# Edge logits in four column bands, a reordered start of the loads, and twelve first passes instead of eight

## The diff under test

Three things change. The logits of batch j of either group go to rows 32j to 32j+31 of the bank, by a matmul of 32 stationary columns; the two groups add into the same four bands, each with its heads in 4 of the 32 columns, so a batch's logits are rows of a tile of 128 partitions, 32 of them used. The scans, the exponential and the transposes then work on 128 rows, and the division picks out the used columns, one product for each group. The early weights move from ScalarE's queue to the sync queue, between the halves of `xT`, which now lie apart in HBM; the constants, with `a` and `b1` as columns, take their place in ScalarE's queue. The first passes on the array are 12.

```diff
-WARM_UP = 8
+WARM_UP = 12
+STRIP = 32
-        a_pad = sb("a_pad", [P, B * (BH + HEADS)])
+        a_pad = sb("a_pad", [P, G, STRIP])
-        fmax, bmax, diff, ex, fsum, total = [sb(n, [BH, E]) for n in
+        fmax, bmax, diff, ex, fsum, total = [sb(n, [P, E]) for n in
-        inv_total = sb("inv_total", [P, EC, BH])
-        attT = sb("attT", [P, EC, BH])
+        inv_total = sb("inv_total", [P, EC, GRP, G * HEADS])
+        attT = sb("attT", [P, EC, G, GH])
...
             for g in range(G):
-                sp.dma_start(xT[:, g * GRP:(g + 1) * GRP, :], xt[:, g * GRP:(g + 1) * GRP, :]).then_inc(s_xt[g], 16)
-            sp.dma_start(cst[:], const).then_inc(S["s_const"], 16)
+                sp.dma_start(xT[:, g * GRP:(g + 1) * GRP, :], xt[g]).then_inc(s_xt[g], 16)
+                if g == 0:
+                    sp.dma_start(we[:], early).then_inc(S["s_early"], 16)
...
-                for b in range(g * GRP, (g + 1) * GRP):
+                for j in range(GRP):
+                    b = g * GRP + j
                     if b % 2 == 0:
                         pe.wait_ge(S["l_ok"], b // 2 + 1)
-                    mm(logits, a_pad[:, b * BH:(b + 1) * BH], l_s[:, b // 2, (b % 2) * E:(b % 2 + 1) * E],
-                       start=b == 0, stop=False)
+                    mm(ps[STRIP * j:STRIP * (j + 1), 0, 0:E], a_pad[:, g, :],
+                       l_s[:, b // 2, (b % 2) * E:(b % 2 + 1) * E], start=g == 0, stop=False, skip_group_check=True)
-            mm(logits, ones[:, 0:BH], log_pick[:], start=False, stop=True).then_inc(S["logit_mm"], 1)
+            mm(ps[:, 0, 0:E], ones[:], log_pick[:], start=False, stop=True, skip_group_check=True).then_inc(S["logit_mm"], 1)
...
-                    at = (k * EC + c) * BH
-                    m = nc.tensor.transpose(ps[:, 0, at:at + BH], t[:, c * P:(c + 1) * P], ident[0:BH, 0:BH])
+                    at = (k * EC + c) * P
+                    m = nc.tensor.transpose(ps[:, 0, at:at + P], t[:, c * P:(c + 1) * P], ident[:])
...
             act.dma_start(wq[:], w_q).then_inc(S["s_wq"], 16)
-            act.dma_start(we[:], early).then_inc(S["s_early"], 16)
+            act.dma_start(cst[:], const).then_inc(S["s_const"], 16)
...
-            done(v.reciprocal(inv_total[:].rearrange("p c r -> p (c r)"), ps[:, 0, EC * BH:2 * EC * BH]))
-            done(v.tensor_tensor(attT[:].rearrange("p c r -> p (c r)"), ps[:, 0, 0:EC * BH],
-                                 inv_total[:].rearrange("p c r -> p (c r)"), ALU.mult))
+            ex_t, total_t = [ps[:, 0, k * E:(k + 1) * E].rearrange("p (c j r) -> p c j r", c=EC, j=GRP)
+                             [:, :, :, 0:G * HEADS] for k in range(2)]
+            done(v.reciprocal(inv_total[:], total_t))
+            for g in range(G):
+                own_heads = slice(g * HEADS, (g + 1) * HEADS)
+                m = v.tensor_tensor(attT[:, :, g, :].rearrange("p c (j h) -> p c j h", j=GRP),
+                                    ex_t[:, :, :, own_heads], inv_total[:, :, :, own_heads], ALU.mult)
+            done(m)
```

More of the change, by code:

```diff
@@ L47, in build @@
     EC = E // P
-    BH = B * HEADS
     DH = P // HEADS
@@ L84, in build @@
         wq = sb("wq", [P, P])
[L85 to L88, removed]
+        we = sb("we", [P, 4 * P])
+        wval, adj, adjT, wout = (we[:, k * P:(k + 1) * P] for k in range(4))
+        wl = sb("wl", [P, 11 * P])
         (wg0, wg1, w1l, w1n, w2l, w2n, wqT, wkT, wvT, wo, adjT_plain) = (wl[:, k * P:(k + 1) * P] for k in range(11))
-        b1_col = wl[:, 11 * P:11 * P + 1]
         lw = sb_early("lw", [P, 2 * SKIPS - 1, 4, P])
@@ L93, in build @@
         rb = sb("rb", [P, 3, P])
-        cst = sb("cst", [P, 4])
-        m_hi2, m_lo2, m_hi1, m_lo1 = (cst[:, k:k + 1] for k in range(4))
+        cst = sb("cst", [P, 6])
+        m_hi2, m_lo2, m_hi1, m_lo1, a_col, b1_col = (cst[:, k:k + 1] for k in range(6))
         ident = sb("ident", [P, P])
@@ L438, in _ @@
                     values(0)
-            logits = ps[0:BH, 0, 0:E]
             def scores(g):
-                for b in range(g * GRP, (g + 1) * GRP):
+                for j in range(GRP):
+                    b = g * GRP + j
                     if b % 2 == 0:
                         pe.wait_ge(S["l_ok"], b // 2 + 1)
-                    mm(logits, a_pad[:, b * BH:(b + 1) * BH], l_s[:, b // 2, (b % 2) * E:(b % 2 + 1) * E],
-                       start=b == 0, stop=False)
-            pe.wait_ge(S["apad_ok"], 1)
+                    mm(ps[STRIP * j:STRIP * (j + 1), 0, 0:E], a_pad[:, g, :],
+                       l_s[:, b // 2, (b % 2) * E:(b % 2 + 1) * E], start=g == 0, stop=False, skip_group_check=True)
+            pe.wait_ge(S["apad_ok"], G)
             scores(0)
@@ L897, in _ @@
             m.then_inc(S["swide_ok"], 1)
-            dve.wait_ge(S["s_early"], 16)
+            dve.wait_ge(S["s_const"], 16)
             dve.wait_ge(S["heads_ok"], 3)
             done(v.tensor_scalar(a_heads[:], head_of[:], a_col, None, ALU.mult))
-            v.tensor_copy(a_pad[:].rearrange("p (b k) -> p b k", b=B)[:, :, 0:HEADS],
-                          a_heads[:].rearrange("p (o h) -> p o h", o=1).broadcast_to([P, B, HEADS]))\
-                .then_inc(S["apad_ok"], 1)
+            for g in range(G):
+                v.tensor_copy(a_pad[:, g, g * HEADS:(g + 1) * HEADS], a_heads[:]).then_inc(S["apad_ok"], 1)
             dve.wait_ge(S["sorted_ok"], 1)
@@ L929, in _ @@
             dve.wait_ge(S["logit_mm"], 1)
-            logits = ps[0:BH, 0, 0:E]
-            done(v.tensor_tensor_scan(fmax[:], reset[0:BH, 0:E], logits, 0.0, ALU.add, ALU.max))
-            done(v.tensor_tensor_scan(bmax[:, ::-1], reset[0:BH, 1:E + 1][:, ::-1], fmax[:, ::-1], 0.0,
+            logits = ps[:, 0, 0:E]
+            done(v.tensor_tensor_scan(fmax[:], reset[:, 0:E], logits, 0.0, ALU.add, ALU.max))
+            done(v.tensor_tensor_scan(bmax[:, ::-1], reset[:, 1:E + 1][:, ::-1], fmax[:, ::-1], 0.0,
                                       ALU.add, ALU.max))
@@ L935, in _ @@
             dve.wait_ge(S["exp_ok"], 1)
-            done(v.tensor_tensor_scan(fsum[:], same[0:BH, 0:E], ex[:], 0.0, ALU.mult, ALU.add))
-            done(v.tensor_tensor(fsum[:], fsum[:], last[0:BH, :], ALU.mult))
-            v.tensor_tensor_scan(total[:, ::-1], same[0:BH, 1:E + 1][:, ::-1], fsum[:, ::-1], 0.0,
+            done(v.tensor_tensor_scan(fsum[:], same[:, 0:E], ex[:], 0.0, ALU.mult, ALU.add))
+            done(v.tensor_tensor(fsum[:], fsum[:], last[:], ALU.mult))
+            v.tensor_tensor_scan(total[:, ::-1], same[:, 1:E + 1][:, ::-1], fsum[:, ::-1], 0.0,
                                  ALU.mult, ALU.add).then_inc(S["total_ok"], 1)
             dve.wait_ge(S["attT_mm"], 1)
-            done(v.reciprocal(inv_total[:].rearrange("p c r -> p (c r)"), ps[:, 0, EC * BH:2 * EC * BH]))
-            done(v.tensor_tensor(attT[:].rearrange("p c r -> p (c r)"), ps[:, 0, 0:EC * BH],
-                                 inv_total[:].rearrange("p c r -> p (c r)"), ALU.mult))
+            ex_t, total_t = [ps[:, 0, k * E:(k + 1) * E].rearrange("p (c j r) -> p c j r", c=EC, j=GRP)
+                             [:, :, :, 0:G * HEADS] for k in range(2)]
+            done(v.reciprocal(inv_total[:], total_t))
+            for g in range(G):
+                own_heads = slice(g * HEADS, (g + 1) * HEADS)
+                m = v.tensor_tensor(attT[:, :, g, :].rearrange("p c (j h) -> p c j h", j=GRP),
+                                    ex_t[:, :, :, own_heads], inv_total[:, :, :, own_heads], ALU.mult)
+            done(m)
             for g in range(G):
@@ L951, in _ @@
                                         bank(g, 2 + c).rearrange("p (h d) -> p h d", h=GH),
-                                        attT[:, c, g * GH:(g + 1) * GH].rearrange("p (h o) -> p h o", o=1)
+                                        attT[:, c, g, :].rearrange("p (h o) -> p h o", o=1)
                                         .broadcast_to([P, GH, DH]), ALU.mult)
                 m.then_inc(S["wv_ok"], 1)
-            dve.wait_ge(S["s_const"], 16)
             dve.wait_ge(S["rbhi_ok"], 1)
@@ L1163, in _, with constants @@
             half_of_result(1)
-def constants():
-    c = np.zeros((P, 4), np.float32)
+def constants(a, b1):
+    c = np.zeros((P, 6), np.float32)
     c[[0, 1], 0] = 1.0
@@ L1172, in constants @@
     c[[1, 3], 3] = 1.0
+    c[:, 4] = a
+    c[:, 5] = b1
     return c
@@ L1206 @@
         "w_q": np.ascontiguousarray(np.asarray(L0_gnn_W_lin).T),
-        "early": cat(np.asarray(L0_gnn_W_val).T, adj, np.asarray(adj).T, np.asarray(L0_gnn_W_out).T,
-                     np.asarray(L0_gnn_a).reshape(P, 1)),
+        "early": cat(np.asarray(L0_gnn_W_val).T, adj, np.asarray(adj).T, np.asarray(L0_gnn_W_out).T),
         "late": cat(L1_gnn_Wg0, L1_gnn_Wg1, L2_gnn_w1_loop, L2_gnn_w1_neigh, L2_gnn_w2_loop, L2_gnn_w2_neigh,
                     Wqkv[:, 0:P].T, Wqkv[:, P:2 * P].T, Wqkv[:, 2 * P:3 * P].T, L3_gnn_Wo,
-                    adj_plain.T,
```

(6 more changed lines are left out.)

## What the kernel has to compute

```python
Xq = (H @ W_lin.T).reshape(bt, n, h, dh);  Xv = (H @ W_val.T).reshape(bt, n, h, dh)
e = einsum('behd,hd->beh', leaky_relu(Xq[:, src] + Xq[:, dst], 0.2), a) + log(A0[src, dst] + EPS)
ex = exp(e - segment_max(e, src)[src]);  attn = ex / segment_sum(ex, src)[src]
Y = segment_sum(attn * Xv[:, dst], src);  return Y @ W_out.T
x = layernorm(x + layer0(x))        # then: graph LSTM, graph convolution, masked attention
```

## Baseline

| | before |
|---|---|
| measured time | 128.8 us (128.54 to 129.34) |
| the profiled execution: its time, span of its slowest core | 128.96 us, 127.0 us (core 6) |
| spans of the 8 cores | 122.5, 124.8, 125.5, 125.9, 125.7, 125.7, 127.0, 123.4 us |
| granted TensorE clock by core | 0.979 to 0.997 of full speed |
| PE, PEld, DVE, ACT, POOL busy | 88%, 68%, 57%, 53%, 12% of the span |
| HBM read, mean rate | 4.28 MB, 38 GB/s over the span |

### Its profile

The page is one execution under the profiler, slowest core; times in us unless marked ns, Lnnn a source line. Parts: engine busy times, 40 slices in busy tenths (PEclk is TensorE's granted clock), DMA queues, the critical chain, the costliest instruction groups (busy, mean ns, idle before and its releaser), DMA issues.

```text
span 127.0 us, 1816 instructions; the slowest of 8 cores (122.5 to 127.0 us)
## 1 busy us (share of the span) xinstructions
PE 112.2 (88%) x643; PEld 86.3 (68%) x645; DVE 71.8 (57%) x240; ACT 67.0 (53%) x176; POOL 14.8 (12%) x39
## 2 busy tenths in 40 slices
PE   5659999999999997999989997989799999799820
PEld 1158956449869775877979897978586684278620
DVE  1814457889892015437366546455894229768761
ACT  4044560601105679595776776685534561835871
POOL 6942000000060003122000000000311000000000
PEclk9999999999999999999999999999999999999998
DMA  2899940000000000000000000000000000000004
GB/s 67 99 351 330 299 201 6 0 0 3 0 0 0 0 5 3 0 0 0 0 0 5 0 0 0 0 0 5 0 0 0 3 0 0 0 5 0 0 6 159
DMA packets 2312, 4.91 MB, mean 39 GB/s; under 512 B 512, under 2 KB 896, under 8 KB 2304
## 3 DMA queue, kind: packets, MB, share of 16 engines
q1 hardware_dynamic: 2016, 4.48, 11.6%
q10 hardware_dynamic: 288, 0.33, 1.1%
HBM read 4.28 MB, written 0.52 MB: 38 GB/s over the span
## 4 chain that ended last, share of the span: by engine, by line
PE 66%; DVE 13%; ACT 11%; DMA 5%; issue 2%; SPq 0%; ACTq 0%
PE ps L539 21%; PE ps L374 11%; DMA xT<-xt 5%; ACT gate_t L750 5%; PE ps L472 3%; PE ps L395 3%; PE ps L447 3%; PE ps L501 3%; DVE stats L986 3%; ACT tanh_c L770 2%; PE ps L650 2%; PE ps L630 2%; DVE uw L1028 2%; PE ps L561 2%; PE ps L420 2%
## 5 line engine op out<-in xcount | busy, mean ns | idle before, releaser
L750 ACT ACTIVATE gate_t<-ps,gate_bias 128x128 f32<-128x128 f32 (+2 forms) x78 | 26.7, 410 | 7.5 <-PE ps L539 7.3
L539 PE MATMUL ps<-hid,lw 128*128 128x128 f32 (+2 forms) x96 | 15.2, 306 | 0.5 <-DVE hid L1041 0.5
L539 PEld LDWEIGHTS ps<-hid,lw 128*128 128x128 f32 x96 | 13.5, 191 | 1.4 <-DVE hid L1041 0.9
L539 PE MATMUL ps<-h_all,lw 128*128 128x256 f32 x52 | 12.3, 389 | 0.8 <-DVE h_all L1041 0.7
L539 PEld LDWEIGHTS ps<-h_all,lw 128*128 128x128 f32 x52 | 9.6, 189 | 3.8 <-DVE h_all L1041 1.6
L343 POOL TENSOR_TENSOR rstd<-var_eps,mhalf 128x4 f32<-128x4 f32 x4 | 4.2, 1042 | 60.4 <-DVE var_eps L994 60.4
L770 ACT ACTIVATE tanh_c<-gate_t 128x256 f32<-128x256 f32 (+2 forms) x22 | 7.7, 357 | 6.1 <-DVE gate_t L1031 5.0
L1025 DVE SCALAR_TENSOR_TENSOR gate_t<-gate_t 128x256 f32<-128x256 f32 (+2 forms) x10 | 3.9, 393 | 11.7 <-ACT gate_t L750 11.7
L1028 DVE SCALAR_TENSOR_TENSOR uw<-gate_t 128x256 f32<-128x256 f32 (+2 forms) x12 | 6.0, 496 | 5.5 <-ACT gate_t L750 5.5
L539 PE MATMUL ps<-h_quads,lw 128*128 128x128 f32 x60 | 7.9, 278 | 0.8 <-DVE h_quads L1041 0.7
L539 PEld LDWEIGHTS ps<-h_quads,lw 128*128 128x128 f32 x60 | 7.2, 192 | 1.3 <-DVE h_quads L1041 1.3
(11 more groups left out here) (194 smaller groups left out, 212.4 us busy)
## 6 DMA issues: line engine op xcount, KB each, us to landing
lw<-lstm_w SPq DMA_DIRECT2D x3, 512.0 KB, 12.3
wl<-late SPq DMA_DIRECT2D x1, 704.5 KB, 9.8
xT<-xt SPq DMA_DIRECT2D x2, 256.0 KB, 6.7
x<-xn SPq DMA_DIRECT2D x1, 512.0 KB, 11.8
out<-o_s SPq DMA_DIRECT2D x2, 256.0 KB, 2.1
we<-early ACTq DMA_DIRECT2D x1, 256.5 KB, 6.7
lw<-lstm_w SPq DMA_DIRECT2D x1, 256.0 KB, 6.8
rb<-row_bias SPq DMA_DIRECT2D x1, 192.0 KB, 6.7
```

Source lines behind the costliest of these rows:

```text
L539: m = mm(gate_at(k, g, q), lw[:, mat, q, :], h, start=opens and q == gates[0], stop=True, skip_group_check=True)
L750: return activation(gate_t[:, g, k % 2, q, 0:w], gate_at(k, g, q), ACT.Tanh, scale=0.5 if p == 1 else 0.25, bias=gate_bias[:, p - 1, q:q + 1])
```

## Forecast, written ahead of the run

Up to layer 0's layer norm, TensorE and before it the input's landing bound the slowest core. Terms 0.5 + 1.8 + 1.3 = 3.6 us; 128.8 - 3.8, with less spread between cores, rounded to 125.0 us, range 123.2 to 127.0.

## Timing with the edit

The kernel now needs 3.7% less time.

| | before | after |
|---|---|---|
| measured time | 128.94 us (128.54 to 129.34, 4 runs) | 124.03 us (123.81 to 124.66, 4 runs) |
| ratio | | 0.963, 95% interval 0.960 to 0.966: faster |
| profiled execution: time, longest span | 128.96, 127.0 us (core 6) | 124.00, 122.0 us (core 1) |
| spans of the 8 cores | 122.5 to 127.0 us | 121.3 to 122.0 us |
| from its issue to the landing of the first half of the input, median of 8 cores (longest) | 6.05 us (6.4) | 4.1 us (4.4) |

A forecast was written before the change was run, and what follows sets the result against it.

The forecast's parts named there:

- The start of the slowest core is bound by the landing of the first half of the input: Before layer 0's layer norm: TensorE bounds the slowest core, and before that the input's first half, landing at 7.59 us.
- A late landing costs a second time, as the array runs slowly after idle time: First query to first edge sum: 5.89 us on core 6, 3.52 on core 0; late input costs 2.1 us landing, 2.4 speed.
- The landing comes about 0.5 us sooner, as the early weights leave the race: Input load on late cores: with 256 KB of early weights no longer beside it, the first half lands about 0.5 us sooner.
- Four more passes bring back 1.8 us: TensorE before the queries: four more first passes fill most of the gap, returning 1.8 us of the 2.4 us.
- this hold: ScalarE at the start: its copy of the queries stands behind the logarithm awaiting early weights, holding part of the 2.4 us.
- The bands overlap by pairs, 0.7 us a group, and VectorE then limits: 1.3 us: Score matmuls: overlapping pairs save 0.7 us each time, 1.4 in all; VectorE's small copies then limit, so 1.3 us booked.
- The second product of the division hides, scans on 128 rows cost the same: Scans and division: 128 rows cost what 32 do; the second product, about 0.2 us, mostly hides behind TensorE.
- The strongest way to the other side: Bands and start: no overlap, switch costs, early cores held back, early weights later; about 129.8 us, slower given 0.03.

## Looking back

### Why the prediction was right in its time and wrong in two of its terms

The main cause of the gain is the new way of the loads: the first half of the input landed a median of 4.05 us after its issue, where it had taken 6.05 us, and with the order and the layout of the loads changed alone the kernel took 126.26 us, 2.2% less than before (ratio 0.978, 0.972 to 0.983), of the 3.7% that the whole change brings (124.03 us, 0.963). All ratios here are to the kernel before as run in the same session. The four bands bring most of the rest, 1.2% alone (127.68 us) and 1.3% on top of the other two edits. The four more first passes bring 1.1% alone (128.13 us) and nothing that can be measured beside the new loads: taken back from the changed kernel they leave it at 0.962.

The forecast was 125.0 us with a range of 123.2 to 127.0, as a sum of 0.5 us for an earlier landing, 1.8 us for an array that is no longer slow after idle time, and 1.3 us for the bands.

- *The start of the slowest core is bound by the landing of the first half of the input.* Right: with the loads alone the latest start of the scores among the cores moved from 16.32 to 13.32 us.
- *A late landing costs a second time, as the array runs slowly after idle time.* The slow array is there and costs time, but idle time is not shown to be its cause. With the passes alone the latest start moved to 13.97 us in the profiled execution though the landing stayed at 6.1 us, and eight query matmuls took 1.05 to 1.16 us on every core, after up to 1.9 us of idle time, where they had taken up to 2.05. With the loads alone one core took 2.04 us for them with no idle time at all. In the profiled executions of the six kernels with eight passes 16 of 48 cores took 1.9 us or more for their first eight query matmuls; in the four kernels with twelve passes none of 32 took over 1.50. So the slow matmuls went with the number of passes ahead of them more than with the gap. The passes alone gave 1.1% over four runs and not the 2.35 us of that one execution, the shortest of them; in the three others the longest core had a lower mean granted clock (0.977 to 0.982), so some slow matmuls may have stayed.
- *The landing comes about 0.5 us sooner, as the early weights leave the race.* Mis-sized by four: the median landing moved from 6.05 to 4.1 us, the longest from 6.4 to 4.4. The forecast saw the order of the loads only. The order alone (the early weights behind the first half in its queue, the constants in the other) gave 1.45% of the time (127.67 us) and 0.75 us of landing in its profiled execution. It left out the layout: with the halves lying apart in HBM, one piece of 256 KB each where a half was 128 pieces of 2 KB in steps of 4 KB, and nothing else changed, the kernel took 127.42 us, 1.05% less (0.6% to 1.5%), and the landing came 1 us sooner in its profiled execution. The shares of time are shown; the shares of landing are not firm, as two kernels with the same new order and old layout had median landings of 5.3 and 4.25 us.
- The order works as a competition for the DMA engines would have it, which is argued and not shown apart, as the same edit also moves the constants to the other queue: in the kernel before, the early weights landed within 0.4 us of the first half on every core, 4.6 to 6.8 us after their issue, from another queue. By the Trainium skill, "DMA: Bandwidth & Descriptors", section "Issuing engines are not separate DMA queues", loads of different engines' queues run on the same 16 DMA engines and interleave; the landings of the kernel before agree.
- *Four more passes bring back 1.8 us.* This step failed. It priced the slow array as if it stayed the limit once the input lands early. Mostly it does not: ScalarE waits for the early weights, takes the logarithm (0.40 us), loads a table (1.28 us) and only then copies the queries, so that with the loads alone the edge sums start at 9.3 to 10.2 us, on a core with slow query matmuls (2.04 us) as well. Not on every core: with the passes taken back from the changed kernel one core of eight had slow query matmuls and started its scores at 14.06 us, where the latest start is 12.95 us with twelve passes; the median time did not show it. Loads alone took 126.26 us, loads and passes 126.07 us. The forecast named this hold and took 0.6 us off for it; it was nearly the whole term. The two misses cancelled in part, and that was luck: 0.5 + 1.8 = 2.3 us were forecast for the start; with passes and loads and no bands the kernel took 126.07 us, 0.9755 of the kernel before, 3.2 us less. The terms add up to 3.6 us, the forecast took 3.8, and 4.9 were measured.
- *The bands overlap by pairs, 0.7 us a group, and VectorE then limits: 1.3 us.* The limit was named rightly, the size was low: the bands gave 1.2% alone and 1.3% on top of the rest, 1.6 us. All four matmuls of a group overlap: 0.57 us where 1.84 us stood, 3.2 times as fast. Twice 1.27 us would be 2.5 us; from the first score to the weighed sums the time fell from 12.27 to 10.48 us (the slowest core of the kernel with the bands alone), 1.8 us. The rest went to VectorE, whose leaky ReLU holds back the second group's matmuls (1.04 us from first to last) and which reaches the first scan without idle time now (0.66 us before). Behind the first scan nothing was won or lost (7.12 us to the weighed sums before, 7.14 us after). By the Trainium skill, "TensorE: Matmul & The Clock Gate", Part 3, "Measured speedup vs the span model", three column tiles of 32 columns run 2.38 times as fast as one after another; four run 3.2 times here, so the trace agrees with such an overlap.
- *The second product of the division hides, scans on 128 rows cost the same.* Right: 0.69 us a scan against 0.68, 0.29 us for both products against 0.22 for the one.
- *The strongest way to the other side: bands that do not overlap, early weights that land later behind the input, and passes that hold back early cores.* The first two did not come: the early weights landed 4.3 to 5.5 us after their issue, that is 6.0 to 7.2 us from the start of the span, where from the other queue they landed at 5.8 to 8.0 us, and no cost of the switch of the array's form can be seen: the full-width matmul starts 0.31 us behind the last matmul start of the group, as before. The twelve passes did hold back cores whose input was early, as feared (they end at 6.8 us on the slowest core, where the input had landed at 4.3), but at no price in time: with eight passes the changed kernel has 0.962, with twelve 0.963.

What stays open: why the kernel is slower with pieces of 2 KB in steps of 4 KB than with the same pieces end to end, and how the gain in landing divides between order and layout. And the layout's share inside the changed kernel (0.9715 without it against 0.963) rests on intervals that overlap a little. What decides on which cores the first query matmuls run slowly is open too.

### What to carry to other kernels

Price an early load by what lands beside it, whatever queue it comes from, and by how it lies in HBM, and look at all the cores: here the latest of eight landings set the time, and moving their median from 6.05 to 4.05 us was worth 2.2%. Before booking a gain for faster matmuls behind a load, follow the other engines that wait for their own loads; the next limit was 2.5 us of ScalarE work behind the early weights. Small matmuls of 32 output rows each belong in different bands of the bank, and their gain is capped by what feeds and drains them.

### What the runs showed of the hardware

- Four fp32 matmuls of 32 stationary columns whose results go to different bands of 32 partitions take 0.57 us together, against 1.84 us in one band, counted from the first of them to the start of the full-width matmul behind them (12.95 to 13.52 us). That matmul starts 0.31 us behind the last start of the group (13.21 us); without the bands the same step took 0.31 us too (17.86 to 18.17 us), so the change to full width shows no cost of its own.
- A load of 256 KB as 2 KB for each of 128 partitions landed 1 us sooner when the pieces lay end to end in HBM (median of eight cores 5.05 us against 6.05 us, one execution each). Two kernels with the same loads differed as much (5.3 and 4.25 us), so it is the time, 1.05% less with a 95% interval of 0.6% to 1.5%, that shows the effect.
- After eight first passes and 1.8 to 2.9 us of idle time the eight query matmuls took between 1.13 and 2.05 us. On core 3 of the kernel before the granted clock of that stretch (third column from the right) read 0.55, near the lower level of 1.2 GHz:

```profile
7.70:9.80 2.10, 2.00 (x10) 0.55 1.09 360
```

On core 6 it read 1.00 in the same stretch, with the matmuls as slow (2.05 us). After twelve passes and idle time of up to 1.9 us they took 1.05 to 1.16 us on all eight cores of the profiled execution. Idle time alone does not tell the two apart: cores 1 and 7 of the kernel before both idled 1.8 us, and took 2.05 and 1.13 us; with the loads alone changed a core that did not idle took 2.04 us.
